# Mamba-2 mixer and FP4 feed-forward on one core: the eight mixer steps written out in place of a loop of three passes

## The chip, the cores and the metric

The kernel runs on one core of a Trainium2 chip. The metric is the device time in microseconds of one execution of the program, as the median of several runs.

## The reference, cut to what matters

The input `u` has one batch, 2048 tokens and 512 features. Two residual layers follow each other, each behind a layer norm; both are computed in fp32 quality.

```
x = u + mixer(layernorm(u))                # Mamba-2, chunks of 64, 16 heads of 64, state of 64
x = x + ffn(layernorm(x))                  # SiLU(gate) * up, weights of 4 bits, then an RMS norm

mixer(x):
    z, xBC, dt = split(x @ W_in.T)         # 1024, 1024 + 64 + 64, 16
    dt = softplus(dt + dt_bias)
    xBC = silu(causal conv of width 4 over the tokens of xBC, plus conv_b)
    y = chunked_scan(x, dt, -exp(A_log), B, C) + x * D
    y = y * silu(z)
    y = y * rsqrt(mean(y * y) + eps) * norm_w
    return y @ W_out.T
```

The scan carries a state from chunk to chunk, so that the tokens are worked through in order.

## The kernel before, in words

The program is written by hand for each engine: one instruction stream for SyncE (SP, which issues the DMAs), TensorE (PE), ScalarE (ACT), GpSimd (POOL) and VectorE (DVE), tied together by counting semaphores. An engine waits until a semaphore has reached a value that grows with the step, such as `1 + s * NC + c`. Nothing plans the order: it is the order of the statements in each stream.

`mixer` works through 2048 tokens in `NB` = 8 steps of `T` = 256 tokens, each of four chunks of 64. Ahead of the steps stands a prologue, which loads and splits the weights and does the projection of block 0. `step(s, par, proj, norm)` exists in each of the five engine functions (`sync`, `tensor`, `scalar`, `gpsimd`, `vector`). It finishes block s (scan, norm, output projection, residual sum) and, where `proj` holds, does the projection, convolution and first scan work of block s + 1; where `norm` holds, it loads and normalises block s + 2. `par` is the parity of the step and chooses between two sets of buffers.

`steps(eng, step)` (L252 to L258) calls `step` eight times on each engine. The first six calls stand in a hardware loop, `eng.Fori`, of three passes with two steps in each (even, then odd); steps 6 and 7 are written out behind it. Inside the loop s is a register's value: every threshold that depends on s, and every DMA address with `bass.ds(s * T, T)` (L263, L304, L319), is computed at run time by register instructions on the engine that needs it. Such an instruction carries in the profile the line for which it computes: L792 (`link`, the semaphore chain of DVE's dependent small operations), L839 and L841 (`convs`). The loop's own add, compare-and-branch and the first register update of a pass carry L254. Each engine has a loop of its own; there is no barrier between engines at its end.

The lines that the prediction's steps touch:

- L327 to L329: the three matmuls of a split product on PE, in `product`. With `m_xt` they are the input projection (`tile`), with `w_out` the output projection (`out_proj`), which is the last PE work of a step together with L378 (`exponents`).
- L526: ACT's `dt_in`, its first instruction of a step, which reads the first projected tile. L553 and L555 follow it (softplus).
- L853: DVE's `one_plus`, its first instruction of a step; it waits for L555.
- L933: DVE's `x1_tile`, the residual sum, twice in a step: for token tile 0 some 8 us before the step's end and for tile 1 as DVE's last instruction.
- L319: SP's store of the step's result.

Behind the mixer comes `ffn` (L1140 and on), whose heads are placed in steps 5 to 7 and whose body starts on DVE when the last residual sum of step 7 is there. It is written out and has no loop.

Of the kernel before, what the change touches and what calls it, by code (L numbers as in the profile page):

```python
# [14 lines left out]
P = 128  # L15
# [15 lines left out]
T = 256  # L31
NB = L // T
NT = T // P
NC = T // CHUNK
# [61 lines left out]
def mixer(nc, ctx, kept, d, early):  # L96
# [7 lines left out]
    def bank(name):  # L104
# [21 lines left out]
    xin = reused[:, 4096:5120].rearrange("p (t d) -> p t d", t=NT)  # L126
# [45 lines left out]
           for t in range(NT)]  # L172
# [76 lines left out]
                s_u, s_ln, s_acum, s_segl, s_gp, s_gc, s_segd, s_segr, s_ep, s_e, s_xp, s_xs, s_xd, s_mc, s_xsd, s_yp,  # L249
                s_ya, s_y, s_sq, s_sum, s_sp, s_state, s_ssq, s_ms, s_diag, s_rb, s_yn, s_yh, *s_yl, s_op, *s_x1,  # L250
                s_x1out, s_ch)
    def steps(eng, step):  # L252

        with eng.Fori(0, (NB - 2) // 2) as r:  # L254
            step(2 * r, 0, True, True)
            step(2 * r + 1, 1, True, True)
        step(NB - 2, 0, True, False)
        step(NB - 1, 1, False, False)  # L258

    def sync(sp, head):  # L260
        def load_x(b):

            sp.dma_start(xin[:], d["u"][bass.ds(b * T, T), :].rearrange("(t p) d -> p t d", p=P)).then_inc(s_xin, 16)  # L263

        def seg_rhs(b, par):
            sp.wait_ge(s_acum, 1 + b + 1)
            sp.wait_ge(s_segr, 1 + 32 * b)
            for part in range(2):
                sp.dma_start(seg_diagonal(d, part),
                             acum_p[part * HEADS:(part + 1) * HEADS, par, :].bitcast(FP32)  # L270
                             .rearrange("p (c l) -> p c l", c=NC)).then_inc(s_segd, 16)
            sp.wait_ge(s_segd, 1 + 32 * (b + 1))
            sp.wait_ge(s_ep, 1 + b * 2 * NC)
            for part in range(2):
                sp.dma_start(seg_r[part * HEADS:(part + 1) * HEADS].rearrange("p c h l -> p (c h l)").bitcast(FP32),
                             seg_rows(d, part)).then_inc(s_segr, 16)

        def first_loads():
            sp.dma_start(xin[:], d["u"][0:T, :].rearrange("(t p) d -> p t d", p=P)).then_inc(s_x0, 16)
            for dst, src in ((ident[:], "ident"), (mask[HALF:P, :], "mask"), (mask[32:HALF, 0:HEADS], "delta")):  # L280
                sp.dma_start(dst, d[src]).then_inc(s_const, 16)
            sp.dma_start(fout, d["w_out"].rearrange("(j p) o -> p j o", p=P)).then_inc(s_o, 16)
            sp.dma_start(norm_w[:], d["norm_w"]).then_inc(s_o, 16)
            for k in range(KD):
                sp.dma_start(fin[:, k, :], d["w_in"][k * P:(k + 1) * P, :]).then_inc(s_i[k], 16)
            for dst, src in ((conv_w, "conv_w"), (conv_b, "conv_b"), (w["a_exp"], "A_log"), (dt_bias, "dt_bias")):
                sp.dma_start(dst[:], d[src]).then_inc(s_c, 16)
            for dst, src in ((keep, "keep"), (part, "part"), (d_skip, "D")):
                sp.dma_start(dst[:], d[src]).then_inc(s_rest, 16)

        first_loads()
        sp.wait_ge(s_xn, 1 + NT)
        load_x(1)
        sp.wait_ge(s_zeros, 1)
        for half in range(2):
            sp.dma_start(d["seg"][half, 0:HEADS * SEG_ROW].rearrange("(r x) -> r x", x=HEADS * CHUNK),
                         zeros[half * HALF:(half + 1) * HALF, :]).then_inc(s_zero, 16)
        sp.wait_ge(s_zero, 32)
        seg_rhs(0, 0)
        sp.wait_ge(s_lo, NU)  # L300

        def step(s, par, proj, norm):
            sp.wait_ge(s_x1out, 1 + s * 16)
            sp.dma_start(x1[:], d["u"][bass.ds(s * T, T), :].rearrange("(t p) d -> p t d", p=P)).then_inc(s_xres, 16)  # L304
            if norm:
                sp.wait_ge(s_xn, 1 + (s + 2) * NT)
                load_x(s + 2)
            if proj:
                seg_rhs(s + 1, 1 - par)
            if proj and not norm:  # L310
                sp.wait_ge(s_free, 1 + NB * NPROJ)
                head(1)
            if not proj:
                sp.wait_ge(s_x1[0], 1 + s)
                sp.wait_ge(s_x1[1], 1 + s)
                head(2)
            sp.wait_ge(s_x1[0], 1 + s + 1)
            sp.wait_ge(s_x1[1], 1 + s + 1)
            sp.dma_start(d["x1"][bass.ds(s * T, T), :].rearrange("(t p) d -> p t d", p=P), x1[:]).then_inc(s_x1out, 16)  # L319
        head(0)  # L320
        steps(sp, step)
        sp.wait_ge(s_x1out, 1 + 16 * NB)

    def tensor(pe, head):
# [183 lines left out]
        transposes(1, 1)  # L508
        exponents(0, 0, 2)
        exponents(0, 0, 3)  # L510
        steps(pe, step)

    def scalar(act, head):
        def xt_hi(b, t, first=False):
# [25 lines left out]
        def silu(b, par, m):  # L540
            i = conv_index(m)
            act.wait_ge(s_conv, 1 + b * NCV + i + 1)
            if m == 0:
                act.wait_ge(s_mc, 1 + max(b - 1, 0) * NC if isinstance(b, int) else 1 + b * NC - NC)
                act.wait_ge(s_gp, 1 + b)
                act.activation(gc[:, par, :], acc[:, 0, :], ACT.Silu).then_inc(s_silu, 1)
                act.activation(bT[HALF:P, :], acc[0:HALF, 0, :], ACT.Silu).then_inc(s_silu, 1)
            else:
                act.activation(xT[par][:, m - 2, :], acc[:, i % ACCS, :], ACT.Silu).then_inc(s_silu, 1)
# [161 lines left out]
        decays(0, 2, first=True)  # L711
        skip(0, 0, 1)
        decays(0, 3, first=True)
        steps(act, step)

    def gpsimd(pool, head):
        def normalise(b):
# [62 lines left out]
        pool.partition_all_reduce(lall[:, 0:1], lmax[:, 0:1], P, bass.bass_isa.ReduceOp.max).then_inc(s_all, 1)  # L780
        normalise(1)
        pool.wait_ge(s_rest, 48)
        steps(pool, step)

    def vector(dve, head):
        links = [0, 0]
# [149 lines left out]
        def step(s, par, proj, norm):  # L936
            links[0], links[1] = AHEAD + s * NCHAIN, 0

            if proj:
                one_plus(s + 1)  # L940
                convs(s + 1, [0])
            for c in range(1, NC):
                if c > (2 if proj else 1):
                    decayed(s, c)
                if not proj and c == NC - 1:
                    head(2)
                add_skip(s, par, c)
                if not proj and c == 1:
                    head(1)
                if c < NC - 1:  # L950
                    mix(s, par, c + 1)
                gated(s, par, c)
                if proj and c == 1:
                    dt_parts(s + 1, 1 - par)
                    decayed(s, 2)
                if proj:
                    convs(s + 1, [LATE[c], IN_CHUNK[c][0]])
            if proj:
                convs(s + 1, [LATE[NC]])
            if norm:  # L960
                ln_stats(s + 2)
            if proj:
                convs(s + 1, IN_TAIL[0:1])
            else:
                head(3)
            dve.wait_ge(s_ssq, 1 + s + 1)
            dve.tensor_scalar(var[:, 0:NT], pM[:, 256:256 + NT], 1.0 / D_INNER, MIX_EPS, ALU.mult,
                              ALU.add).then_inc(s_ms, 1)
            dve.wait_ge(s_ms, 1 + s + 1)
            rsqrt(s + 2)  # L970
            for t in range(NT):
                dve.tensor_scalar(diag[:, t, :], ident[:], rs[:, t:t + 1], Y_SCALE, ALU.mult, ALU.mult
                                  ).then_inc(s_diag, 1)
            if proj:
                dt_b_g(s + 1, 1 - par)
            else:
                head(4)
            dve.wait_ge(s_rb, 1 + s + 1)
            y_norm(par, 0)
            for half in range(2):  # L980
                js = slice(half * JT // 2, (half + 1) * JT // 2)
                dve.wait_ge(s_yh, 1 + 2 * s * NT + half + 1)
                dve.tensor_tensor(y_l[0][:, js, :], xT[par][:, js, 0:P], y_h[0][:, js, :],
                                  ALU.subtract).then_inc(s_yl[0], 1)
            if proj:
                x_dt(s + 1, 1 - par, 0, 0)
            y_norm(par, 1)
            if proj:
                x_dt(s + 1, 1 - par, 0, 1)
                mix(s + 1, 1 - par, 0)  # L990
                decayed(s + 1, 0)
                x_dt(s + 1, 1 - par, 1, 0)
                second(s + 1, 1 - par)
            else:
                head(5)
            dve.wait_ge(s_xres, 1 + s * 16 + 16)
            x1_tile(s, 0)
            if proj:
                x_dt(s + 1, 1 - par, 1, 1)
            if norm:  # L1000
                xt_lo(s + 2, 0)
            if proj:
                decayed(s + 1, 1)
            if norm:
                xt_lo(s + 2, 1)
            if proj and not norm:
                head(0)
            if not proj:
                head(6)
            x1_tile(s, 1)  # L1010
# [102 lines left out]
        xt_lo(1, 0)  # L1113
        decayed(0, 1)
        xt_lo(1, 1)
        steps(dve, step)

    ends = {"x1_ready": (s_x1[1], 1 + NB), "x1_stored": (s_x1out, 1 + 16 * NB)}
    return sync, tensor, scalar, gpsimd, vector, ends
# [669 lines left out]
```

## Time and profile before

| what | value |
|---|---|
| median of 3 runs | 884.3 us (883.81 to 885.54) |
| the profiled execution's own time | 883.84 us |
| its span, first to last instruction | 882.1 us, so 1.7 us lie around it |
| mean granted TensorE clock | 0.965 |
| prologue of the mixer | up to some 100 us |
| mixer steps 0 to 7 | some 100 to 555 us |
| feed-forward | some 555 us to the end |

A row of the timeline has the start in us from the span's start, the duration in us, engine, line, operation, written and read tiles, shapes, the number of merged instructions, and in brackets the idle time of the engine before it and what ended it. Register, branch, semaphore and DMA-issuing instructions belong to an engine's sequencer: the profile marks them with a q (PEldq, ACTq) and doesn't count them as busy. PE stands for the matmuls, PEld for its weight loads and, as PEldq, for its sequencer.

### The profile page before, as it was taken

The page shows a single profiled execution, that of the slowest core. Times are in us where ns is not written, and L with a number is a line of the kernel's source. Part 1 is how long each engine was busy: PE and PEld are TensorE (multiplying, and loading weights), DVE is VectorE, ACT ScalarE, POOL GpSimd, SP SyncE. Part 2 cuts the span into 40 slices and gives each one's busy share as a digit, 9 for nine tenths or more (in the row PEclk, how much of TensorE's full clock was granted, in tenths as well). Part 3 has the DMA queues.
Part 4 walks back from the last instruction along what each step waited for, and adds up shares of the span by engine and source line. Part 5 has one row for each costly group of instructions (what it writes and reads, how often), then busy time and mean ns, then how long its engine had stood idle before and what let it go on. Part 6 is the DMA issues. An engine that isn't in the chain of part 4 may idle for free.

```text
span 882.1 us, 14865 instructions
## 1 busy us (share of the span) xinstructions
PE 717.0 (81%) x4976; PEld 417.9 (47%) x4976; DVE 672.9 (76%) x1267; ACT 528.6 (60%) x1055; POOL 322.8 (37%) x303
## 2 busy tenths in 40 slices
PE   0258788988879878889888885756699999999997
PEld 0246555664656555656656543322234444444443
DVE  5586698696785985986978799899887667875671
ACT  4665765766657756656667553345666676666651
POOL 6001042151150340431512312256776566566640
PEclk9988899999999999999999996979989999999999
DMA  9115010300301202102003033300000000010012
GB/s 341 49 20 121 1 28 1 98 2 7 95 1 43 56 2 75 28 1 89 11 1 75 5 129 109 119 1 0 1 0 1 1 1 1 1 48 1 1 66 77
DMA packets 16439, 37.67 MB, mean 43 GB/s; under 512 B 3616, under 2 KB 3808, under 8 KB 15328
## 3 DMA queue, kind: packets, MB, share of 16 engines
q1 hardware_dynamic: 16352, 36.59, 14.0%
q8 instruction: 45, 0.74, 0.4%
q14 instruction: 42, 0.34, 0.1%
HBM read 27.41 MB, written 9.18 MB: 41 GB/s over the span
## 4 chain that ended last, share of the span: by engine, by line
issue 35%; PE 33%; DVE 15%; POOL 11%; ACT 6%; POOLq 0%; DVEq 0%; DMA 0%; ACTq 0%
POOL late L731 7%; PE f_pQ L1284 7%; PE f_pQ L1285 7%; PE f_pD L1296 4%; PE f_pD L1297 4%; PE f_pD L1298 4%; POOL xn L723 3%; PE pA L327 1%; PE pA L329 1%; PE pA L328 1%; DVE wf L1462 1%; POOL late L745 1%; DVE acc L842 1%; DVE f_parts_b L1470 1%; DVE f_parts_a L1470 1%
## 5 line engine op out<-in xcount | busy, mean ns | idle before, releaser
L327 PE MATMUL pA<-m_xt_h,early_w_in_h 128*128 128x259 f16 x576 | 162.2, 282 | 54.5 <-DVE early_w_in_l L1038 23.5
L731 POOL TENSOR_TENSOR late<-late 128x256 f32<-128x256 f32 (+2 forms) x96 | 77.1, 803 | 284.2 <-ACT late L597 278.1
L328 PE MATMUL pA<-m_xt_l,early_w_in_h 128*128 128x259 f16 x576 | 160.5, 279 | 0.0
L329 PE MATMUL pA<-m_xt_h,early_w_in_l 128*128 128x259 f16 x576 | 160.3, 278 | 0.0
L1403 POOL TENSOR_TENSOR f_parts_a<-f_parts_a,f_parts_b 128x512 f32<-128x512 f32 x88 | 114.6, 1303 | 116.1 <-DVE f_parts_b L1470 116.1
L842 DVE SCALAR_TENSOR_TENSOR acc<-raw,conv_w,acc 128x256 f32<-128x256 f32 x216 | 102.3, 514 | 6.6 <-ACT raw L538 3.7
L1470 DVE SCALAR_TENSOR_TENSOR f_parts_a<-f_pQ,early_gsc,f_parts_a 128x512 f32<-128x512 f32 x88 | 65.8, 747 | 49.9 <-ACT f_parts_a L1330 43.7
L1330 ACT ACTIVATE f_parts_a<-f_pQ,early_gsc 128x512 f32<-128x512 f32 x88 | 60.4, 686 | 72.2 <-PE f_pQ L1285 71.6
L327 PEld LDWEIGHTS pA<-m_xt_h,early_w_in_h 128*128 128x128 f16 x576 | 57.5, 100 | 89.4 <-issue 30.3
L1284 PE MATMUL f_pQ<-early_w_in_l,early_word 128*128 128x512 f16 x176 | 71.8, 408 | 30.4 <-DVE f_parts_b L1470 14.3
L1285 PE MATMUL f_pQ<-early_w_in_l,early_word 128*128 128x512 f16 x176 | 71.3, 405 | 0.0
L1284 PE MATMUL f_pQ<-xt_h,early_word 128*128 128x512 f16 x176 | 67.7, 385 | 1.4 <-DVE f_parts_b L1470 1.4
L1470 DVE SCALAR_TENSOR_TENSOR f_parts_b<-f_pQ,early_gsc,f_parts_b 128x512 f32<-128x512 f32 x88 | 65.2, 741 | 4.4 <-ACT f_parts_b L1330 4.3
L1285 PE MATMUL f_pQ<-xt_l,early_word 128*128 128x512 f16 x176 | 67.7, 385 | 0.0
L1330 ACT ACTIVATE f_parts_b<-f_pQ,early_gsc 128x512 f32<-128x512 f32 x88 | 59.8, 679 | 4.4 <-PE f_pQ L1285 4.4
L328 PEld LDWEIGHTS pA<-m_xt_l,early_w_in_h 128*128 128x128 f16 x576 | 57.6, 100 | 9.7 <-issue 1.4
L329 PEld LDWEIGHTS pA<-m_xt_h,early_w_in_l 128*128 128x128 f16 x576 | 56.8, 99 | 9.5
L1296 PE MATMUL f_pD<-wd_h,h_h 128*128 128x512 bf16 x154 | 58.4, 380 | 0.8 <-issue 0.8
L1297 PE MATMUL f_pD<-wd_h,h_l 128*128 128x512 bf16 x154 | 58.4, 379 | 0.0
L1298 PE MATMUL f_pD<-wd_l,h_h 128*128 128x512 bf16 x154 | 58.4, 379 | 0.0
L1407 POOL TENSOR_TENSOR h_l<-f_h,h_h 128x512 f16<-128x512 f32 x44 | 56.3, 1280 | 2.2 <-ACT h_h L1339 2.0
L327 PE MATMUL pA<-w_out_h,late 128*128 128x512 f16 x128 | 49.7, 388 | 8.4 <-ACT late L564 3.4
(212 smaller groups left out, 1558.2 us busy)
## 6 DMA issues: line engine op xcount, KB each, us to landing
late<-in_w_in SPq DMA_DIRECT2D x4, 1152.0 KB, 13.5
early_reused<-in_u SPq DMA_DIRECT2D x8, 512.0 KB, 5.0
seg_r<-seg_scratch SPq DMA_DIRECT2D x16, 256.0 KB, 5.2
late<-in_u SPq DMA_DIRECT2D x8, 512.0 KB, 3.7
x_scratch<-late SPq DMA_DIRECT2D x8, 512.0 KB, 2.8
out<-f_o SPq DMA_DIRECT2D x3, 1024.0 KB, 4.5
decay<-in_w_out SPq DMA_DIRECT2D x1, 2048.0 KB, 8.1
early_w_in_h<-x_scratch SPq DMA_DIRECT2D x2, 1024.0 KB, 5.8
```

The source lines that it names most:

```text
L327: nc.tensor.matmul(out, a_h, b_h, start=start, stop=False)
L328: nc.tensor.matmul(out, a_h, b_l, start=False, stop=False)
L329: return nc.tensor.matmul(out, a_l, b_h, start=False, stop=stop)
L731: pool.tensor_tensor(q[:, 0:m], q[:, 0:m], q[:, m:2 * m], ALU.add).then_inc(s_sum, 1)
L842: ins = dve.scalar_tensor_tensor(acc[:, i % ACCS, :], raw[:, i % RING, k:k + T], conv_w[:, m, k:k + 1], acc[:, i % ACCS, :], ALU.mult, ALU ...
L1284: nc.tensor.matmul(pQ[f % QB][:, :], w, xt_h[i % 2][:, k, :], start=True, stop=False)
L1285: nc.tensor.matmul(pQ[f % QB][:, :], w, xt_l[i % 2][:, k, :], start=False, stop=True).then_inc(s_fill, 1)
L1296: nc.tensor.matmul(out[:, :], h_h[i % 2][:, g, ts], wd_h[:, g, :], start=g == 0, stop=False)
L1297: nc.tensor.matmul(out[:, :], h_l[i % 2][:, g, ts], wd_h[:, g, :], start=False, stop=False)
L1330: act.activation((part_a, part_b)[n][:, gu, G % 2, :], pQ[f % QB][:, :], ACT.Copy, scale=gsc[:, g, gu, 2 * n:2 * n + 1]).then_inc(s_eva, 1)
L1403: pool.tensor_tensor(a, a, part_b[:, gu, G % 2, :], ALU.add).then_inc(s_c, 1)
L1470: dve.scalar_tensor_tensor(p, pQ[f % QB][:, :], gsc[:, g, gu, 2 * n + 1:2 * n + 2], p, ALU.mult, ALU.add).then_inc(s_evd, 1)
```

## The change

`steps` no longer takes the engine and opens no loop. It calls `step` for s = 0 to 7 with Python numbers. The same instructions of the engines are issued in the same order with the same thresholds; where a threshold or a DMA address was computed in registers, it is now a constant of the instruction. `proj` is true up to step 6 and `norm` up to step 5, as before. In `silu` the branch that told a register from a number goes, and the value is the same.

```diff
-    def steps(eng, step):
-
-        with eng.Fori(0, (NB - 2) // 2) as r:
-            step(2 * r, 0, True, True)
-            step(2 * r + 1, 1, True, True)
-        step(NB - 2, 0, True, False)
-        step(NB - 1, 1, False, False)
+    def steps(step):
+
+        for s in range(NB):
+            step(s, s % 2, s < NB - 1, s < NB - 2)
...
-            sp.dma_start(xin[:], d["u"][bass.ds(b * T, T), :].rearrange("(t p) d -> p t d", p=P)).then_inc(s_xin, 16)
+            sp.dma_start(xin[:], d["u"][b * T:(b + 1) * T, :].rearrange("(t p) d -> p t d", p=P)).then_inc(s_xin, 16)
...
-            sp.dma_start(x1[:], d["u"][bass.ds(s * T, T), :].rearrange("(t p) d -> p t d", p=P)).then_inc(s_xres, 16)
+            sp.dma_start(x1[:], d["u"][s * T:(s + 1) * T, :].rearrange("(t p) d -> p t d", p=P)).then_inc(s_xres, 16)
...
-            sp.dma_start(d["x1"][bass.ds(s * T, T), :].rearrange("(t p) d -> p t d", p=P), x1[:]).then_inc(s_x1out, 16)
+            sp.dma_start(d["x1"][s * T:(s + 1) * T, :].rearrange("(t p) d -> p t d", p=P), x1[:]).then_inc(s_x1out, 16)
...
-        steps(sp, step)
+        steps(step)
...
-                act.wait_ge(s_mc, 1 + max(b - 1, 0) * NC if isinstance(b, int) else 1 + b * NC - NC)
+                act.wait_ge(s_mc, 1 + max(b - 1, 0) * NC)
```

The calls of `steps` in `tensor`, `scalar`, `gpsimd` and `vector` change in the same way as that in `sync`.

## Rows read from the trace of the kernel before

**Rows 1.** Busy time by stretch: us, PE, PEld, DVE, ACT, POOL, PEclk, DMA share, GB/s.

```profile
100.00:533.00 433.00, 366.88 (x3311) 247.73 (x3309) 347.67 (x695) 276.65 (x608) 115.56 (x122) 1.00 0.15 41
...
575.00:646.00 71.00, 46.09 (x164) 16.25 (x165) 64.31 (x91) 38.71 (x66) 47.62 (x36) 0.86 0.00 1
646.00:882.00 236.00, 230.37 (x1081) 106.08 (x1079) 159.31 (x282) 141.99 (x258) 128.46 (x103) 1.00 0.05 19
```

**Rows 2.** The loop's line L254: durations in ns min/median/max, first and last start.

```profile
L254 PEldq COMPARE_BRANCH  x3: 83/3382/3782, 216.5 to 459.9; - x3
...
L254 DVEq COMPARE_BRANCH  x3: 55/63/63, 218.5 to 461.9; - x3
...
L254 ACTq COMPARE_BRANCH  x3: 40/45/45, 219.1 to 462.5; - x3
```

**Rows 3.** Timeline of PE, then ACT, at the first return of the loop.

```profile
217.98 0.38 PE L329 MATMUL pA<-w_out_h,late 128*128 128x512 f16 x1
...
220.70 0.28 PE L327 MATMUL pA<-m_xt_h,early_w_in_h 128*128 128x259 f16 x1 [1.89 <-issue]
...
222.33 0.56 ACT L526 ACTIVATE dts<-pA,dt_bias,unscale 64x256 f32<-64x256 f32 x1 [2.33 <-PE pA L329]
```

**Rows 4.** Timeline of PE, then ACT, where the loop is left.

```profile
461.39 0.38 PE L329 MATMUL pA<-w_out_h,late 128*128 128x512 f16 x1
...
462.06 0.28 PE L327 MATMUL pA<-m_xt_h,early_w_in_h 128*128 128x259 f16 x1
...
463.61 0.56 ACT L526 ACTIVATE dts<-pA,dt_bias,unscale 64x256 f32<-64x256 f32 x1 [0.20 <-PE pA L329]
```

**Rows 5.** Timeline of DVE: L933 for token tile 0 in steps 1 to 6.

```profile
210.70 0.75 DVE L933 SCALAR_TENSOR_TENSOR late<-pA,unscale,late 128x512 f32<-128x512 f32 x1
...
272.66 0.74 DVE L933 SCALAR_TENSOR_TENSOR late<-pA,unscale,late 128x512 f32<-128x512 f32 x1
...
332.52 0.75 DVE L933 SCALAR_TENSOR_TENSOR late<-pA,unscale,late 128x512 f32<-128x512 f32 x1
...
394.23 0.75 DVE L933 SCALAR_TENSOR_TENSOR late<-pA,unscale,late 128x512 f32<-128x512 f32 x1
...
454.10 0.75 DVE L933 SCALAR_TENSOR_TENSOR late<-pA,unscale,late 128x512 f32<-128x512 f32 x1
...
513.85 0.74 DVE L933 SCALAR_TENSOR_TENSOR late<-pA,unscale,late 128x512 f32<-128x512 f32 x1
```

**Rows 6.** Timeline of DVE: L853, its first instruction in steps 2, 4, 5 and 6.

```profile
225.35 0.29 DVE L853 TENSOR_SCALAR dts<-dts 64x256 f32<-64x256 f32 x1 [6.20 <-ACT dts L555]
...
346.78 0.28 DVE L853 TENSOR_SCALAR dts<-dts 64x256 f32<-64x256 f32 x1 [5.80 <-ACT dts L555]
...
406.85 0.29 DVE L853 TENSOR_SCALAR dts<-dts 64x256 f32<-64x256 f32 x1 [4.16 <-ACT dts L555]
...
466.56 0.28 DVE L853 TENSOR_SCALAR dts<-dts 64x256 f32<-64x256 f32 x1 [4.00 <-ACT dts L555]
```

**Rows 7.** Register instructions of two lines of DVE in the loop: durations, first and last start.

```profile
L792 DVEq ALU_OP  x108: 40/40/40, 106.1 to 436.6; - x108
...
L841 DVEq ALU_OP  x102: 40/40/52, 104.3 to 433.7; - x102
```

**Rows 8.** DMA queue of PE's instructions, packets and MB: in 215 to 230 us, then in 455 to 470 us.

```profile
q8 instruction: 3, 0.05, 1.4%
...
q8 instruction: 1, 0.02, 0.4%
```

**Rows 9.** Timeline of PE at the lower, then at the upper level of the clock.

```profile
580.35 0.63 PE L1284 MATMUL f_pQ<-early_w_in_l,early_word 128*128 128x512 f16 x1
580.77 0.63 PE L1285 MATMUL f_pQ<-early_w_in_l,early_word 128*128 128x512 f16 x1
...
652.34 0.38 PE L1284 MATMUL f_pQ<-xt_h,early_word 128*128 128x512 f16 x1
652.55 0.38 PE L1285 MATMUL f_pQ<-xt_l,early_word 128*128 128x512 f16 x1
```

More of the change, by code:

```diff
@@ L510, in tensor @@
         exponents(0, 0, 3)
-        steps(pe, step)
+        steps(step)
     def scalar(act, head):
@@ L713, in scalar @@
         decays(0, 3, first=True)
-        steps(act, step)
+        steps(step)
     def gpsimd(pool, head):
@@ L782, in gpsimd @@
         pool.wait_ge(s_rest, 48)
-        steps(pool, step)
+        steps(step)
     def vector(dve, head):
@@ L1115, in vector @@
         xt_lo(1, 1)
-        steps(dve, step)
+        steps(step)
     ends = {"x1_ready": (s_x1[1], 1 + NB), "x1_stored": (s_x1out, 1 + 16 * NB)}
```

## The prediction, as it was made before the changed kernel ran

> **What bounds the kernel now.** The page's busy shares run over two very different halves, so I began with the busy time by stretch. In the 433 us that hold the steps but the last, PE is busy 366.88, DVE 347.67, ACT 276.65 and POOL 115.56 us [rows 1]: 85, 80, 64 and 27%. No engine is full. A step is set by a ring of hand-overs between PE, ACT and DVE, and a stall of one of them at the wrong moment lengthens the step by itself. The granted TensorE clock is 1.00, its upper level of 2.4 GHz, from 100 to 533 us [rows 1], so it plays no part in the steps.
>
> Then I read the line of the loop. Each engine meets its compare-and-branch three times. On PE it took 83 ns once and 3.38 and 3.78 us the other two times; on DVE and ACT it never took over 63 ns [rows 2]. The loop turns back twice (after steps 1 and 3) and is left once (after step 5). The last branch of PE starts at 459.9 and its next matmul is out at 462.06 without idle time before it [rows 2, 5], so the 83 ns are those of leaving. Whether ACT and DVE lose time behind a branch that is itself short, this row can't say.
>
> The timeline shows it. At the first return PE starts the last matmul of the output projection at 217.98 and the next projection at 220.70, 2.72 us later, with 1.89 us idle put down to "issue"; ACT's first instruction comes at 222.33 [rows 3]. Where the loop is left the same two steps of PE lie 0.67 us apart and ACT follows at 463.61, 2.22 us after the matmul of 461.39 instead of 4.35 us [rows 4]. So a return costs PE 2.05 us and ACT 2.13 us of real start. PE's branch stood for 3.78 us; 3.78 - 0.08 - 2.05 = 1.65 us of it were covered by matmuls that were queued ahead of it. At the first return the queue of instructions moved three blocks in 15 us for PE, against one where the loop is left [rows 8]: a return makes it load code again.
>
> **The change, part by part.** I measure with two instructions that occur once a step on DVE at the same place: L933 for tile 0, late in a step, and L853, DVE's first of the next. Two stretches make up a step: the crossing from L933 to the next L853, and the inside from L853 to L933.
>
> *The two returns go.* The crossings [rows 5, 6]: after step 1, 225.35 - 210.70 = 14.65; after step 3, 346.78 - 332.52 = 14.26; after step 4, between the two steps of a pass, 406.85 - 394.23 = 12.62 (the one after step 2 repeats it); after step 5, where the loop is left, 466.56 - 454.10 = 12.46. A return costs 14.65 - 12.62 = 2.03 and 14.26 - 12.62 = 1.64, together 3.67 us. That is what the hand-overs did not absorb, and the place where the path went: DVE waits there for L555, ACT for PE.
>
> *The inside of the step behind a return.* Insides: step 2, 272.66 - 225.35 = 47.31; step 4, 394.23 - 346.78 = 47.45; step 5, 47.25; step 6, 513.85 - 466.56 = 47.29 [rows 5, 6]. Steps 2 and 4 are 0.06 and 0.20 over step 5. Without a return ahead of them I give both back: 0.26 us. The periods of L933 say the same: 61.96 and 61.71 us over a return against 59.86 and 59.87 without one [rows 5].
>
> *The registers go.* This is where the trace bounds the cost only from its ends. There are 108 + 102 instructions of 40 ns on two lines of DVE [rows 7]; wholly on the path those alone would be 8.4 us. The other end is nothing. What decides is step 6, which already runs with constants: its inside takes 47.29 against 47.25 in step 5 with registers, so inside a step they are hidden under the instruction that is still executing, and I take nothing. At the crossing behind step 5, whose second half has constants (and the cheap branch beside it), 12.46 stand against 12.62: 0.16 us. The five other crossings get that too: 5 x 0.16 = 0.80 us. Step 6 lacks the norm of a later block, so it can flatter the constants by what that work costs there; the other half of a crossing, the tail of a step, is never seen without registers and could bring as much again.
>
> *DMA addresses by constants.* SP issues three DMAs a step in a ring where it mostly waits; their computing takes less than its slack. Nothing. If that slack were gone, the load of the residual would be late at L933, and none of those rows shows idle time ahead of it [rows 5].
>
> *Entering the loop* takes a few instructions on each engine, once, of the size of those of the other lines [rows 7]. I take nothing.
>
> Nothing is added and nothing is moved past a queue. Steps 6 and 7 and the feed-forward keep their code and begin earlier. The feed-forward's body is released by the last residual sum of step 7, so an earlier mixer is an earlier end, one for one.
>
> Sum: 3.67 + 0.26 + 0.80 = 4.73 us. The profiled execution took 883.84 us (span 882.1) and would take 879.1; it lies 0.46 us under the median of 884.3, and against the median I forecast 884.3 - 4.7 = 879.6 us.
>
> **The rivals.** A difference of 0.2%, 1.8 us, is about what a measurement of this kernel can tell from no change.
>
> *The branch is cheap and the loss stays.* Leaving costs at most 83 ns on the three engines shown [rows 2]. If returning were no dearer and the 2.03 and 1.64 us belonged to something else in these places, only the registers' 0.80 us and about three branches would be won: 1 us, 883.3 us. For it: ACT's and DVE's own branches look cheap. Against it: PE's own branch stood 3.78 us, the code blocks moved just then [rows 8], and the step from odd to even that leaves the loop shows none of it [rows 4]. The Trainium skill, Advanced Engine Details and Errata, Control Flow Timing, states some 108 ns for a compare-and-branch; by it two returns would be worth an estimated 0.2 us and the kernel would stay at 884.1 us. The 83 ns of leaving agree with that page, the 3.78 us of returning don't.
>
> *Fetching in a straight line stalls too.* PE now runs through six steps of code instead of two. If one load of code were late at one or two places, each would cost up to the 2.05 us that it costs PE at a return: 881.7 to 883.7 us. Against it: steps 0 and 1 of the first pass, and the inside of every later step, run through fresh code, and the insides differ by 0.2 us. The Trainium skill, Runtime: NRT & Kernel Launch, Instruction fetch mechanics, sides with the forecast here (blocks are prefetched in order, and only a taken branch out of the window waits).
>
> *The registers are on the path after all.* If the six tails give 0.16 us each as well, and the first entry too, 4.73 + 7 x 0.16 = 5.85 us go: 878.4 us. For it: no tail of a step with constants and full work was ever seen.
>
> *Slower: the granted clock.* Behind 575 us the granted clock averages 0.86, and from 646 us on it is 1.00 while PE is busy 230.37 of 236 us [rows 1]. In the first stretch DVE bounds (64.31 of 71 us) and the lower level costs little; in the second it would tell in full, since matmuls of 512 columns follow each other every 0.42 us at the lower level and every 0.21 us at the upper [rows 9], so that every us at 1.2 GHz costs 0.5 us. An earlier start moves the work against the moment at which the clock rises. If full clock came later by D us of the second stretch, D / 2 would be lost: the gain is gone at D = 9.4 us and slower by over 0.2% begins at 13 us, some 886.2 us. For it: the change of level lies right at that border. Against it: what PE did before the rise at 646 stays as it is, only earlier, and the three runs lie within 1.7 us.
>
> **How the numbers follow.** The forecast of 879.6 (878.6 to 880.6 by 12.46 or 12.62 as the price of a crossing) has 0.80. The branch that is cheap has 0.05, one or two stalls in the straight line 0.07 (of that 0.05 still faster by over 1.8 us), registers on the path 0.05, the clock 0.03. Faster by over 0.2%: 0.80 + 0.05 + 0.05 = 0.90; within it 0.05 + 0.02 = 0.07; slower 0.03. The range goes from 878.2, which takes in the registers' rival, to 881.9, the first stall: it leaves out the cheap branch, the clock and part of the stalls.
>
> **What would show it.** Right: L254 is gone; PE's step from the last output matmul to the next projection is 0.67 us at all six crossings into steps 1 to 6; all crossings are 12.4 to 12.6 us and all insides 47.2 to 47.3; L933 repeats every 59.7 us; the code queues move single blocks with no cluster. Wrong: a period of 61 us or more at any step, or an idle stretch over 1 us on PE put down to issue inside a step; insides that become shorter than 47.2 (registers mattered); or equal periods and an unchanged end, which would put the loss in the feed-forward, in the busy time and clock of the stretch behind it.

## The result, and the profile after

| | before | written out |
|---|---|---|
| median of 6 runs each | 884.05 us (882.99 to 885.54) | 878.98 us (877.38 to 881.61) |
| profiled execution: own time, span | 883.84, 882.1 us | 881.61, 879.6 us |
| instructions in the trace | 14865 | 13723 |

The ratio is 0.9943 with a 95% interval of 0.9925 to 0.9962: 5.0 us less, between 3.4 and 6.6. The profiled execution is the slowest of its six, 2.6 us over the median, so its span says less about the change than its steps do. All lines behind L258 moved up by three: L933 is now L930, L853 is L850, L526 is L523, L327 to L329 are L324 to L326.

First the timeline of DVE with the two markers, around the former first return, the ordinary crossing after it, and the former second return:

```profile
211.60 0.74 DVE L930 SCALAR_TENSOR_TENSOR late<-pA,unscale,late 128x512 f32<-128x512 f32 x1
223.99 0.28 DVE L850 TENSOR_SCALAR dts<-dts 64x256 f32<-64x256 f32 x1 [4.00 <-ACT dts L552]
271.37 0.74 DVE L930 SCALAR_TENSOR_TENSOR late<-pA,unscale,late 128x512 f32<-128x512 f32 x1
283.75 0.28 DVE L850 TENSOR_SCALAR dts<-dts 64x256 f32<-64x256 f32 x1 [4.00 <-ACT dts L552]
330.93 0.74 DVE L930 SCALAR_TENSOR_TENSOR late<-pA,unscale,late 128x512 f32<-128x512 f32 x1
343.32 0.28 DVE L850 TENSOR_SCALAR dts<-dts 64x256 f32<-64x256 f32 x1 [4.00 <-ACT dts L552]
```

The crossings are 12.39, 12.38 and 12.39 us, where [rows 5, 6] gave 14.65, 12.62 and 14.26. DVE waits the same 4.00 us ahead of its first instruction everywhere. Then the timeline of PE and ACT at the former first return, which answers to [rows 3]:

```profile
218.82 0.38 PE L326 MATMUL pA<-w_out_h,late 128*128 128x512 f16 x1
...
219.49 0.28 PE L324 MATMUL pA<-m_xt_h,early_w_in_h 128*128 128x259 f16 x1
...
221.04 0.56 ACT L523 ACTIVATE dts<-pA,dt_bias,unscale 64x256 f32<-64x256 f32 x1
```

219.49 - 218.82 = 0.67 us, the distance where the loop was left; it is 0.67 us at all six crossings. The DMA queue of PE's instructions moved, from 215 to 230 us, one block where it had moved three [rows 8]:

```profile
q8 instruction: 1, 0.02, 0.4%
```

One thing is new. The first two of these stretches lie at the same place of steps 1 and 2 (columns as in [rows 1]), the last one just ahead of the second:

```profile
195.80:199.20 3.40, 3.40 (x28) 2.51 (x26) 3.30 (x7) 1.59 (x3) 3.05 (x2) 1.00 0.02 5
255.40:258.80 3.40, 3.40 (x16) 2.21 (x14) 3.30 (x7) 1.55 (x3) 3.02 (x2) 0.50 0.00 0
252.00:255.40 3.40, 2.33 (x23) 1.74 (x21) 2.37 (x14) 0.78 (x2) 1.33 (x2) 1.00 0.00 0
```

In step 2 the granted clock fell to 0.50, the lower level of 1.2 GHz, and 16 matmuls of PE lie in the stretch instead of 28. It fell again at 374.9 and 494.4 us, in steps 4 and 6. The insides of the seven steps are 47.16, 47.17, 47.38, 47.17, 47.37, 47.16 and 47.48: the lower stretch costs 0.21 and 0.20 us in steps 2 and 4. Step 6 is longer anyway (47.29 us at full clock when the kernel ran again, see below), so that it costs 0.19 us there.

To compare kernels without what lies ahead of the steps and behind them I use three numbers of each profile: the six crossings (the residual sum of tile 0 to DVE's first instruction of the next step), the insides, and the stretch from DVE's first instruction of step 0 to the residual sum of step 6, which is their sum. For the loop: six crossings of 79.24 us, seven insides of 331.04 us, 410.28 in all. Written out: 74.34 + 330.90 = 405.24, which is 5.04 us less. Ahead of that stretch the profiled execution lost 1.30 us (step 0 began at 104.87 instead of 103.57 us), and behind it 1.24 us (879.6 - 510.11 = 369.49 against 882.1 - 513.85 = 368.25). That is how 5.04 us became 2.5 us of span in this one execution; the medians differ by 5.07. What lies behind step 6 takes 366.6 to 370.6 us over the profiles of all runs, so a single time of a kernel tells little about differences of a few us.

### The profile page after: what moved, and what is told of

It reads as the page before. It is cut to its first block, busy times and chain, and to the rows that moved or that the text cites. A ratio compares the mean times of both kernels' runs of the same rounds, so it can differ in the third digit from the quotient of the medians.

```text
span 879.6 us, 13723 instructions
## 1 busy us (share of the span) xinstructions
PE 724.7 (82%) x4955; PEld 422.3 (48%) x4976; DVE 672.8 (76%) x1267; ACT 529.9 (60%) x1055; POOL 322.4 (37%) x303
## 4 chain that ended last, share of the span: by engine, by line
PE 52%; DVE 24%; ACT 13%; issue 8%; POOL 2%; DVEq 0%; ACTq 0%; DMA 0%; POOLq 0%
PE f_pQ L1281 7%; PE f_pQ L1282 7%; PE pA L324 5%; PE pA L326 5%; PE pA L325 5%; PE f_pD L1294 4%; PE f_pD L1295 4%; DVE acc L839 4%; PE f_pD L1293 3%; DVE late L904 2%; PE pS L403 2%; POOL late L728 2%; PE pE L375 2%; PE pY L395 1%; DVE late L896 1%
## 5 line engine op out<-in xcount | busy, mean ns | idle before, releaser
L324 PE MATMUL pA<-m_xt_h,early_w_in_h 128*128 128x259 f16 x576 | 164.5, 286 | 48.5 <-DVE early_w_in_l L1035 23.5
L326 PE MATMUL pA<-m_xt_h,early_w_in_l 128*128 128x259 f16 x576 | 162.9, 283 | 0.0
L325 PE MATMUL pA<-m_xt_l,early_w_in_h 128*128 128x259 f16 x576 | 162.8, 283 | 0.0
L324 PEld LDWEIGHTS pA<-m_xt_h,early_w_in_h 128*128 128x128 f16 x576 | 58.3, 101 | 85.7 <-issue 25.6
L326 PEld LDWEIGHTS pA<-m_xt_h,early_w_in_l 128*128 128x128 f16 x576 | 57.6, 100 | 10.4
L324 PE MATMUL pA<-w_out_h,late 128*128 128x512 f16 x128 | 49.5, 387 | 6.7 <-DVE late L980 2.4
L896 DVE TENSOR_TENSOR late<-decay,gc 128x1024 f32<-128x1024 f32 x32 | 38.9, 1217 | 18.9 <-ACT decay L569 18.9
```

The source lines that it names most:

```text
L324: nc.tensor.matmul(out, a_h, b_h, start=start, stop=False)
L325: nc.tensor.matmul(out, a_h, b_l, start=False, stop=False)
L326: return nc.tensor.matmul(out, a_l, b_h, start=False, stop=stop)
```

## The experiments

Each kernel below was timed beside the loop, whose median in the series of the first four was 885.41 us (15 executions) instead of 884.05, so the ratio says more than the time. The kernels with one execution each had one of the loop beside them, of 887.36 or 882.58 us. All kernels are the kernel before with another `steps`, or with `steps` for some engines and a written-out copy of it for the rest:

```python
    def written_out(step):
        for s in range(NB):
            step(s, s % 2, s < NB - 1, s < NB - 2)
```

**Registers without a loop.** Returns and registers go together in the change; this one takes the returns alone.

```diff
-        with eng.Fori(0, (NB - 2) // 2) as r:
-            step(2 * r, 0, True, True)
-            step(2 * r + 1, 1, True, True)
+        for i in range((NB - 2) // 2):
+            regs = nc.alloc_registers(f"pass_{i}", engines=bass.OrderedEngineSet([eng.engine]))
+            nc.regs_mov(regs, i)
+            r = nc.snap(regs, min_val=0, max_val=(NB - 2) // 2 - 1)
+            step(2 * r, 0, True, True)
+            step(2 * r + 1, 1, True, True)
```

> No loop on any engine, but the step number of steps 0 to 5 still comes from a register, with the same register instructions as in the loop. Theory (returns and registers are two separate costs): the crossings after steps 1 and 3 fall from 14.65 and 14.26 to the 12.62 us of an ordinary crossing with registers, all crossings into steps 1 to 5 are 12.6, insides 47.2 to 47.3; against the loop 3.7 to 4.0 us go, about 880.2 us. Rival (registers are hidden everywhere, and the written-out kernel's 12.39 comes from the missing branches and block loads alone): all crossings 12.4 and the time is that of the changed kernel, 879.0 us.

Measured: 880.5 us median of 4, ratio to the loop 0.9948 (0.9931 to 0.9965). Crossings 12.63, 12.63, 12.62, 12.62, 12.62 and, into step 6 with its constants, 12.47; insides 47.24 to 47.28, at full clock; sum of the seven steps 406.37 us. The timeline of DVE at the former first return (12.63 us apart):

```profile
210.80 0.74 DVE L936 SCALAR_TENSOR_TENSOR late<-pA,unscale,late 128x512 f32<-128x512 f32 x1
...
223.43 0.29 DVE L856 TENSOR_SCALAR dts<-dts 64x256 f32<-64x256 f32 x1 [4.16 <-ACT dts L558]
```

The theory holds: the returns were worth 410.28 - 406.37 = 3.91 us, and the registers at least the 406.37 - 405.24 = 1.13 us that are left (the lower clock of the written-out kernel hides some 0.6 us more). The times alone don't separate the two kernels: their ratios to the loop are 0.9948 and 0.9943. The rival, registers hidden everywhere, falls.

**A loop that asks for its first block ahead.** The loop stays as it is, but every pass begins with an instruction that has the sequencer load the loop's first block before the branch comes.

```diff
-        with eng.Fori(0, (NB - 2) // 2) as r:
+        with nc.Fori(0, (NB - 2) // 2, engines=bass.OrderedEngineSet([eng.engine]), hint_back_edge=True) as r:
```

> The loop as before, with one more sequencer instruction at the head of every pass that asks for the loop's first code block ahead of the branch. Theory (a return costs because the code is loaded only when the branch is taken): PE's branch falls from 3.4 to 3.8 us to under 0.3 us, the crossings after steps 1 and 3 come down to 12.6 to 12.8 us, time 880.2 us, 3.7 us under the loop. Rival (something else in these places costs the time, or the load cannot be had in advance): crossings stay at 14.3 to 14.7 and the time at 884 us.

Measured: 880.44 us median of 4, ratio 0.9939 (0.992 to 0.9957). Crossings 12.62 to 12.63 and 12.46 into step 6, sum 406.37 us: the same, to the hundredth, as without a loop. The rows of the loop's line and the timeline of PE at the first return:

```profile
L254 PEldq BRANCH_PREFETCH_HINT  x3: 31/36/45, 97.9 to 337.8; - x3
...
L254 PEldq COMPARE_BRANCH  x3: 87/352/388, 217.7 to 457.1; - x3
```

```profile
219.07 0.38 PE L329 MATMUL pA<-w_out_h,late 128*128 128x512 f16 x1
...
219.74 0.28 PE L327 MATMUL pA<-m_xt_h,early_w_in_h 128*128 128x259 f16 x1
```

The same branch, taken at the same place, stands 0.35 to 0.39 us instead of 3.4 to 3.8 (forecast: under 0.3), and the queued matmuls cover that: the distance is 0.67 us. The queue of PE's code agrees. In the loop one block moves while the first branch stands (216.5 to 220.3 us); in the hinted loop none does (217.7 to 218.0 us), and from 215 to 230 us it is two blocks instead of three:

```profile
q8 instruction: 2, 0.03, 1.0%
```

So the loop and the taken branch cost the path nothing where the block behind the branch has been asked for ahead; the wait for that block is the price.

**One return instead of two.** The loop makes two passes, and steps 4 to 7 are written out.

```diff
-        with eng.Fori(0, (NB - 2) // 2) as r:
+        with eng.Fori(0, 2) as r:
...
-        step(NB - 2, 0, True, False)
-        step(NB - 1, 1, False, False)
+        for s in range(4, NB):
+            step(s, s % 2, s < NB - 1, s < NB - 2)
```

> The loop makes two passes (steps 0 to 3), steps 4 to 7 are written out: one return instead of two. Theory: the crossing after step 1 stays at 14.65, the one after step 2 at 12.6, those after steps 4 and 5 are 12.4 as in the written-out kernel; the one after step 3, where the loop is now left, 12.5. Time 884.05 - 1.8 - 0.2 - 0.5 = 881.6 us. Rival (the first return pays for something that the second would otherwise pay): one return costs more than 2.5 us, 883 us.

Measured: 883.17 us median of 6, ratio 0.9961 (0.9947 to 0.9975), 3.5 us less (2.2 to 4.7) where 2.4 were forecast; the medians of this series differ by 2.2 us. Crossings 12.62, 14.22, 12.62, 12.46, 12.39, 12.39, sum with the insides 407.57 us, 2.71 less than the loop. The remaining return costs 1.60 us, less than the 2.03 that this place cost in the first profile of the loop. The pattern 12.62 (registers in the tail and the head), 12.46 (in the tail of the step alone), 12.39 (none) stands in one kernel. The rival, under which one return costs more than 2.5 us, falls. Step 5 takes 47.36 us here at full clock instead of 47.17: two sums of DVE in a row (L842) take 1.62 us where they take 1.43 in the written-out kernel, and no run takes that apart. An inside can so differ by 0.2 us for another reason than the clock.

**One engine at a time.** In six kernels only the engines named keep the loop; the diff for PE alone is

```diff
-        steps(sp, step)
+        written_out(step)
...
-        steps(act, step)
+        written_out(step)
...
-        steps(pool, step)
+        written_out(step)
...
-        steps(dve, step)
+        written_out(step)
```

> The loop on TensorE alone; the four other engines run the written-out steps. Theory (the path goes through PE's branch): PE's branch still takes 3.4 to 3.8 us, ACT waits for it, crossings after steps 1 and 3 are 14.2 to 14.5, others 12.4 to 12.6; 879.0 + 3.7 to 4.2 = 883 us. Rival (ACT's and DVE's late code is the path and PE, two banks ahead, has the slack): crossings 12.4 to 12.6 everywhere, 879.3 us.

> The loop on ScalarE alone, the others written out. Theory (each engine's return is late by itself, and the late ones stand beside each other rather than in a row): ACT's first instruction of the step behind a return comes some 2 us late as in the loop on all engines, so crossings after steps 1 and 3 are 14.0 to 14.6, about 883 us, although TensorE has its code. Rival (TensorE's branch alone is the path): crossings 12.4 to 12.6 everywhere, 879.3 us. The register instructions left on ACT add 0.05 to 0.2 us to every crossing into steps 1 to 5.

> The loop on VectorE alone. Theory: its first instruction of a step waits 4 us for ScalarE anyway, which covers the load of its code; crossings after steps 1 and 3 are at most 0.3 us over the others, 12.4 to 12.8; some 879.5 us. Register instructions on its dependent chains, if they are on the path, show in the insides: 47.25 instead of 47.17. Rival (VectorE's return counts like ScalarE's): crossings of 14, 883 us.

> The loop on the DMA-issuing engine and on GpSimd alone. Their bodies are short (64 and 243 instructions in all against 2487 on TensorE). Theory: no load is needed or it is covered, crossings 12.4, insides 47.2, 879.0 us. Rival: the residual's load or the sums of squares come late behind a return and crossings after steps 1 and 3 grow by 0.5 us or more.

> The loop on GpSimd alone. With the loop on GpSimd and the DMA-issuing engine the insides at full clock were 47.25 instead of 47.17 us, crossings 12.39. Theory (GpSimd's register instructions stand in the chain of dependent sums of squares that the norm waits for): insides 47.25 here too. Rival (the DMA-issuing engine's registers delay the scratch transfers that the first scan work waits for): insides 47.17.

> The loop on the DMA-issuing engine alone. Theory (GpSimd is the one): insides 47.17, crossings 12.39. Rival: insides 47.25.

Measured, in us (an ordinary crossing is one between two steps of a pass):

| loop on | crossings at the returns | ordinary crossing | inside at full clock | sum |
|---|---|---|---|---|
| all | 14.66, 14.26 | 12.62 | 47.25 | 410.28 |
| PE | 14.49, 14.43 | 12.46 | 47.15 | 409.11 |
| ACT | 13.63, 13.55 | 12.54 | 47.17 | 408.03 |
| DVE | 12.40, 12.39 | 12.39 | 47.18 | 405.34 |
| SP and POOL | 12.39, 12.39 | 12.40 | 47.25 | 405.76 |
| POOL | 12.39, 12.39 | 12.39 | 47.25 | 405.69 |
| SP | 12.40, 12.40 | 12.39 | 47.17 | 405.36 |
| none | 12.39, 12.39 | 12.38 | 47.17 | 405.24 |

PE alone was also timed: 883.75 us median of 10, ratio 0.9987 (0.9971 to 1.0004) to the loop, where 883 was forecast. The others have one time each (882.36 for ACT, 881.32 for DVE, 880.88, 880.37 and 880.05 for the three last rows with a loop), which is too little for tenths of a per cent; the verdicts rest on the profiles.

*Returns.* PE's branch gives the whole price. With the loop on PE alone it reads

```profile
L254 PEldq COMPARE_BRANCH  x3: 83/3671/3702, 217.1 to 459.7; - x3
```

and the returns cost 14.49 - 12.46 = 2.03 and 14.43 - 12.46 = 1.97 us, no less than in the loop on all engines. PE alone can't be told from that loop by its time. ACT alone costs 13.63 - 12.54 = 1.09 and 1.01 us, less than my theory gave it (14.0 to 14.6). Its timeline, first return:

```profile
221.73 0.56 ACT L531 ACTIVATE dts<-pA,dt_bias,unscale 64x256 f32<-64x256 f32 x1 [2.33 <-PE pA L334]
222.19 0.55 ACT L541 ACTIVATE acc<-pA,conv_b,conv_w 128x256 f32<-128x256 f32 x1
```

Its first instruction is as late as in the loop on all engines (2.33 us of idle time, the same as in [rows 3]), but PE had its code and projected the second tile meanwhile, so ACT's second instruction follows after 0.46 us; in the kernel with registers alone it comes after 1.41 us, because it has to wait for PE. ACT so makes up 0.95 of its 2 us. In the loop on all engines both are late together and one price covers both. The row of ACT's branch shows none of this: the branch stands 0.045 us, and the next instruction of ACT's sequencer starts 3.01 us behind it at the first return and 2.93 at the second. With the loop on DVE alone the same gap is 2.79 and 2.73 us, and DVE's 4 us of waiting cover it. On SP and POOL returns cost nothing.

*Registers.* An ordinary crossing is 0.07 us longer with PE's registers, 0.15 with ACT's and 0.00 with those of DVE, SP and POOL; the sum, 0.22, is the 0.23 of all together. The inside is 0.08 us longer with POOL's registers alone (124 register instructions in all, some 20 a step), which no expectation had named before the run with SP and POOL together showed it, and 0.01 with DVE's (427, some 70 a step). Where POOL's come in shows on its timeline, with the loop on POOL alone and then on SP alone:

```profile
189.01 1.66 POOL L736 TENSOR_TENSOR late<-late 128x256 f32<-128x256 f32 x3 [0.16 <-POOL late L736]
```

```profile
186.67 3.64 POOL L736 TENSOR_TENSOR late<-late 128x256 f32<-128x256 f32 x6 [2.01 <-ACT late L602]
```

The two last chains of three sums run as one piece without registers. With them POOL sits idle for 0.16 us between the chains, where the threshold of its next wait is computed, and the last sum ends 26.35 us into the inside instead of 26.27. PE's square sums wait for that end.

**The written-out kernel and the loop, once more each**, for their spread and their clock.

> The changed kernel once more, for its own spread. Theory: crossings 12.39, insides 47.17 in steps at full clock; if the shorter step puts TensorE's idle stretches in a place where the granted clock falls, a lower stretch shows again once every second step and those insides are 0.2 us longer. Rival (those lower stretches were of that one execution): the clock is 1.00 from 105 to 520 us and all insides are 47.17.

Measured: 879.51 us (one execution). Crossings 12.39 to 12.40; insides 47.50, 47.16, 47.49, 47.17, 47.48, 47.16, 47.29; sum 405.62. The granted clock fell again in every second step, at 136.4, 255.9 and 375.4 us, and those insides are 0.31 to 0.33 us longer, more than forecast. Step 6, whose clock is full here, takes 47.29 us.

```profile
136.40:139.80 3.40, 3.40 (x16) 2.30 (x15) 3.02 (x7) 1.23 (x2) 3.36 (x2) 0.51 0.00 0
```

> The kernel before once more, for its spread and its clock. Theory (lower stretches of the clock inside the steps come only with the shorter, written-out step): the granted clock is 1.00 from 105 to 520 us, crossings 12.62, 14.2 to 14.7 over the returns, insides 47.25. Rival (they come by the execution): one or more lower stretches show and lengthen an inside by 0.2 to 0.3 us.

Measured: 886.42 us (one execution). The clock is 1.00 throughout the steps:

```profile
105.00:520.00 415.00, 354.34 (x3137) 239.74 (x3135) 334.67 (x664) 265.61 (x584) 109.67 (x116) 1.00 0.14 35
```

Crossings 12.62, 14.41, 12.63, 14.19, 12.63, 12.46, as forecast; insides 47.26, 47.24, 47.70, 47.23, 47.44, 47.25, 47.30. The 0.46 us in step 2 don't come from the clock: the step stands behind a return, whose price splits between crossing and inside in another way (1.79 + 0.46 us here, 2.03 + 0.06 in the first profile). The timeline of PE shows it, in step 2 and then in step 3:

```profile
226.48 0.39 PE L398 MATMUL pY<-late,xs 128*64 128x64 f32 x6
...
285.53 0.86 PE L398 MATMUL pY<-late,xs 128*64 128x64 f32 x22
```

PE's first matmul of L398 in the step comes 0.72 us behind DVE's first instruction in step 2 (225.76 us), and 0.56 us ahead of it in step 3 (286.09 us). In the first profile it comes 0.20 and 0.47 us behind it after the two returns, where the insides are 0.06 and 0.20 us longer.

Over all profiles the lower stretches go with the length of a step. Six profiles in which two steps in a row take 119.3 to 119.6 us with such a stretch in them, and a single one without it 59.55 to 59.64 us (written out twice; the loop on DVE, on SP, on POOL, on both) show two or three between 105 and 520 us, each in an even step. The loop on ACT (120.7 us for two steps over a return) shows one, in step 3. None shows in the loop, its repeat and the loop on PE (121 us and more), in registers alone and the hinted loop (119.8), nor in the kernel with two passes, in which only steps 4, 5 and 6 of these seven are written out. In the six profiles a stretch costs 0.19 to 0.33 us. The busy time of PE just ahead of a fall is the same as at the same place of a step without one, 4.50 us of 248.6 to 255.4 us and 4.51 us of 189.0 to 195.8 us in the written-out kernel. Why the chip grants less after the one and not after the other, and whether the length of the step is the cause, no run here tells.

## Why the prediction was right, and where it was off

The forecast was 879.6 us, 4.7 under the median then shown; measured were 878.98, 5.07 under the loop. The mechanism of the returns was right and shown. That the sum came so close is in part luck: in the steps the returns gave 3.91 us, the registers 1.72 us (1.24 at the crossings, 0.48 inside), over twice their term of 0.80, and a lower clock, which had no term, took back 0.59 us, which makes the 5.04.

- **The two returns, 3.67 us:** right, with the place and the size. Without a loop the same crossings are 12.63 and 12.62: 2.03 + 1.64 us. That it is PE's load of code was read from the branch of 3.78 us; the hinted loop shows it, and the loop on PE alone shows that PE's is enough for the whole price. I had put the path through PE alone ("ACT for PE"). That is half of it: ACT's own return makes its first instruction 2 us late as well, with PE's code there, and costs 1.0 to 1.1 us by itself; the timeline of both engines late together could not show it.
- **The insides behind a return, 0.26 us:** right, 331.04 - 330.79 = 0.25 with registers alone. The second profile of the loop shows that this share varies with how late PE comes (0.06 to 0.46 us in step 2).
- **The registers, 0.80 us at the crossings:** too small. The term said 0.16 for each of five; the six crossings with registers alone and without any sum to 75.58 and 74.34 us, so 1.24 us. The missing part is the tail of a step, named as unseen in the text: 12.62 with registers in tail and head, 12.46 in the tail alone, 12.39 with none, so the head of a step brings 0.16 us and its tail 0.07.
- **Inside a step nothing:** wrong by 0.08 us in each of steps 0 to 5, 0.48 us in all (330.79 us with registers alone against 6 x 47.17 + 47.29 = 330.31 us without, at full clock). "Hidden under the instruction that is still executing" holds for DVE's 427 register instructions, not for POOL's 124, some of which stand between sums that wait for each other. Comparing step 6 (47.29, with constants) with step 5 (47.25, with registers) hid it, for step 6 is 0.12 us longer than the others with constants everywhere too; what makes it so, no run took apart.
- **The clock as a rival:** it did come, in another place. Three lower stretches within the steps took back 0.59 us (0.21, 0.20, 0.19 by the single steps) of the 1.72 us that registers are worth, so that 1.13 stayed. In the profiled execution the prologue and what lies behind step 6 were 2.5 us longer as well. The loop's own two profiles show such differences too (368.25 and 370.02 us behind step 6), so I don't put them down to the change. For the same reason it is luck that the medians differ by just what the steps do.
- **The cheap branch:** fell. Two returns were worth 3.9 us. The Trainium skill (Advanced Engine Details and Errata, Control Flow Timing) states some 108 ns for a compare-and-branch; on PE the branch took 83 ns where it was not taken, 352 and 388 ns where it was taken with its block asked for ahead, and 3.3 to 3.8 us where it was taken without. The Trainium skill (Runtime: NRT & Kernel Launch, Instruction fetch mechanics) says that a taken branch out of the window waits for its block, and that blocks are fetched in order otherwise. The traces agree: the straight line shows 0.67 us at all six crossings, and a block moved while the taken branch stood.
- **The signs to look for:** L254 gone, 0.67 us at all six crossings, crossings of 12.38 to 12.40, single blocks in the window of the former return: all came. The insides were to be 47.2 to 47.3; those with a lower stretch were 47.37 to 47.48. Insides under 47.2, announced as the sign that registers mattered, came as well.

## What to carry to other kernels

Read a loop's price where the loop is left: the same code with and without the return stands in one trace, and the ordinary crossing beside it bounds the price of the registers from below (0.16 of 0.23 us here, and nothing of the inside). Where blocks of code move at the return, asking for the first one ahead of the branch is worth as much as having no return (3.91 us both here) and keeps the program short; the registers' 1.13 to 1.72 us stay. The number of register instructions says little about their price: 20 a step on POOL cost 0.08 us, 70 a step on DVE 0.01 us. Look at whether they stand between instructions that wait for each other. And set the terms of a sum against the steps, not against the total alone, or two misses that cancel stay unseen.

## What was not expected of the hardware

With steps 0.3 us shorter the TensorE clock fell to its lower level once every second step, 119.5 us apart, in both profiles of the written-out kernel and in neither of the loop, with nothing different in PE's busy time just before. It cost 0.2 to 0.3 us each time and took back a part of the gain. That the two go together is shown; the cause is open.
